# A decoder layer on eight cores: half of six output-projection chunks multiplied in plain fp32 instead of as split products

## What was changed

In the chunks `("o", 0)` to `("o", 5)`, tiles 0 and 1 (the first half) are multiplied as one plain fp32 product each, `left_whole` x raw tile; tiles 2 and 3 stay three split products each. `w_high` and `w_low` of the first half are not made. ScalarE copies the first half of the turned z to `left_whole` (f32) and the second half to `left_high`; VectorE makes `left_low` of the second half alone. The raw tile of such a chunk is loaded anew when TensorE has finished the chunk.

```diff
+WHOLE = set()
+HALF_WHOLE = {("o", g) for g in range(NG - 2)}
+PARTS = [() if chunk in WHOLE else (1,) if chunk in HALF_WHOLE else tuple(range(HALVES)) for chunk in ORDER]
...
-LOW_DONE = [HALVES * (c + 1) for c in range(NCHUNK)]
+PART_COUNT = [sum(len(parts) for parts in PARTS[:c]) for c in range(NCHUNK + 1)]
+PART_DONE = {(c, h): PART_COUNT[c] + i + 1 for c, parts in enumerate(PARTS) for i, h in enumerate(parts)}
...
+    left_whole = sb("left_whole", [P, KH * P])
...
             if c >= RAW:
 
-                sp.wait_ge(dve_low, LOW_DONE[c - RAW])
+                if len(PARTS[c - RAW]) == HALVES:
+                    sp.wait_ge(dve_low, PART_COUNT[c - RAW + 1])
+                else:
+                    sp.wait_ge(pe_chunk, c - RAW + 1)
...
-        def high(c, halves=range(HALVES)):
-
-            if c >= SPLIT:
+        def high(c, halves=None):
+
+            halves = PARTS[c] if halves is None else halves
+            if halves and c >= SPLIT:
                 act.wait_ge(pe_chunk, c - SPLIT + 1)
             for h in halves:
                 if c == 0 and h == 0:
                     act.wait_ge(ld_first, 16)
-                elif h == 0 or c == 0:
+                elif h == halves[0] or c == 0:
                     act.wait_ge(ld_raw[c % RAW], 16 * (c // RAW + 1))
...
-            act.activation(left_high[:, 0, :], ps_turn[:, :], ACT.Copy, scale=half_gnorm[:, :]).then_inc(act_zt, 1)
+            first, second = half_wide
+            if ("o", g) in HALF_WHOLE:
+                act.activation(left_whole[:, :], ps_turn[:, first], ACT.Copy, scale=half_gnorm[:, :])
+                act.activation(left_high[:, 0, second], ps_turn[:, second], ACT.Copy, scale=half_gnorm[:, :]).then_inc(act_zt, 1)
+            else:
+                act.activation(left_high[:, 0, :], ps_turn[:, :], ACT.Copy, scale=half_gnorm[:, :]).then_inc(act_zt, 1)
...
-            for h in range(HALVES) if which is None else (which,):
-                dve.wait_ge(act_high, HALVES * c + h + 1)
+            for h in PARTS[c] if which is None else (which,):
+                if h not in PARTS[c]:
+                    continue
+                dve.wait_ge(act_high, PART_DONE[c, h])
...
-            dve.scalar_tensor_tensor(out=left_low[:, 0, :], in0=ps_turn[:, :], scalar=half_gnorm[:, :],
-                                     in1=left_high[:, 0, :].bitcast(F32), op0=ALU.mult,
+            cols = half_wide[1] if ("o", g) in HALF_WHOLE else slice(0, WIDE)
+            dve.scalar_tensor_tensor(out=left_low[:, 0, cols], in0=ps_turn[:, cols], scalar=half_gnorm[:, :],
+                                     in1=left_high[:, 0, cols].bitcast(F32), op0=ALU.mult,
...
-                if k % KH == 0:
-                    wait_parts(c, k // KH)
-                parts = w_high[:, c % SPLIT, k, :], w_low[:, c % SPLIT, k, :]
-                mm = product3(pe, out, left(k), parts, first and k == 0, last and k == KT - 1)
+                if k // KH in PARTS[c]:
+                    if k % KH == 0:
+                        wait_parts(c, k // KH)
+                    parts = w_high[:, c % SPLIT, k, :], w_low[:, c % SPLIT, k, :]
+                    mm = product3(pe, out, left(k), parts, first and k == 0, last and k == KT - 1)
+                else:
+                    if k % KH == 0:
+                        pe.wait_ge(ld_raw[c % RAW], 16 * (c // RAW + 1))
+                    mm = pe.matmul(out, left(k), raw[:, c % RAW, k, :], start=first and k == 0, stop=last and k == KT - 1)
...
-                return left_high[:, slot, k * P:(k + 1) * P], left_low[:, slot, k * P:(k + 1) * P]
+                cols = slice(k * P, (k + 1) * P)
+                if (kind, g) in HALF_WHOLE and k < KH:
+                    return left_whole[:, cols]
+                return left_high[:, slot, cols], left_low[:, slot, cols]
```

More of the change, by code:

```diff
@@ L986, in wait_parts @@
         def wait_parts(c, h):
-            pe.wait_ge(dve_low, LOW_DONE[c] - (h == 0))
+            pe.wait_ge(dve_low, PART_DONE[c, h])
         def multiply(kind, g, out, left, first, last, amid={}):
```

## The computation

```python
x = x + attn(layernorm(x))        # linear attention with decay
x = x + xattn(layernorm(x), ctx)  # cross attention with softmax, 32 heads
x = x + ffn(layernorm(x))         # 16 experts, top 2, and a shared expert

# the end of attn, where the change acts:
y = (y_intra + y_inter).reshape(B, H, L, D).transpose(0, 2, 1, 3)
y = y / sqrt(mean(y * y, axis=-1) + RMS_EPS) * gnorm_w
gate = (hidden_states @ Wg.T).reshape(B, L, H, D)
z = y * (gate * sigmoid(gate))
return z.reshape(B, L, H * D) @ Wo.T     # Wo: 512 x 4096
```

## Baseline

| | |
|---|---|
| time before, median of 3 runs | 302.32 us (301.96 to 304.35) |
| profiled execution | 301.81 us, span 299.5 us on the core of the page, 297.4 to 299.9 us on all |
| busy: TensorE, VectorE, ScalarE | 282.8 us (94%), 273.4 us (91%), 239.3 us (80%) |
| GpSimd | 50.6 us (17%) |
| DMA | 82.31 MB, mean 275 GB/s |
| `w_low` on VectorE, 128x1024 (half a chunk) | x150, 190.9 us, mean 1316 ns |
| `w_high` on ScalarE, 128x1024 (half a chunk) | x150, 149.6 us, mean 1061 ns |
| `ps_out` products, three lines of `product3` | x76 each, mean 424, 394 and 395 ns |
| `left_high` from `ps_turn` on ScalarE, 128x512 | x8, mean 689 ns |
| load of a gate chunk, 1 MB, issue to landing | median 7.0 us |

### Its profile

How to read it: one execution, slowest core, us unless ns; L and a number is a source line. 1 busy time by engine, 2 the same in 40 slices (tenths; PEclk the granted TensorE clock), 3 DMA queues, 4 the chain that set the end, 5 groups by cost and what they waited for, 6 DMA issues and landing times.

```text
span 299.5 us, 4272 instructions; the slowest of 8 cores (297.4 to 299.9 us)
## 1 busy us (share of the span) xinstructions
PE 282.8 (94%) x1411; PEld 224.3 (75%) x1411; DVE 273.4 (91%) x423; ACT 239.3 (80%) x447; POOL 50.6 (17%) x44
## 2 busy tenths in 40 slices
PE   6897999999999999998998999999999999689996
PEld 2575777877777877886687888888888867568885
DVE  2499799999999999998998989999999989999992
ACT  4389698879779779995989998987987776967850
POOL 1031034504415315210020110110110000000000
PEclk9999799999999999999999999999999999999999
DMA  6999999888768888999699999999988783869801
GB/s 159 287 355 341 364 301 298 278 275 279 288 222 257 293 265 262 293 309 315 246 300 303 336 337 335 349 320 315 294 286 271 277 281 118 304 227 297 321 1 35
DMA packets 13414, 82.31 MB, mean 275 GB/s; under 512 B 1744, under 2 KB 2256, under 8 KB 3920
## 3 DMA queue, kind: packets, MB, share of 16 engines
q1 hardware_dynamic: 13392, 82.04, 83.0%
HBM read 81.77 MB, written 0.26 MB: 274 GB/s over the span
## 4 chain that ended last, share of the span: by engine, by line
PE 56%; DVE 26%; ACT 7%; DMA 6%; issue 4%; SPq 1%; ACTq 0%; DVEq 0%
DVE w_low L588 15%; PE ps_proj L117 9%; PE ps_proj L119 9%; PE ps_proj L118 9%; PE ps_out L117 5%; PE ps_out L119 5%; PE ps_out L118 5%; PE ps_turn L1073 4%; DMA raw<-in_v 4%; ACT w_high L311 3%; DMA raw<-in_xq 2%; PE ps_y L1184 2%; PE ps_score L1173 2%; PE ps_y L1133 2%; PE ps_side L1073 1%
## 5 line engine op out<-in xcount | busy, mean ns | idle before, releaser
L588 DVE TENSOR_TENSOR w_low<-raw,w_high 128x1024 fp32r<-128x1024 f32 x150 | 190.9, 1316 | 7.3 <-ACT w_high L311 7.2
L311 ACT ACTIVATE w_high<-raw 128x1024 fp32r<-128x1024 f32 x150 | 149.6, 1061 | 11.0 <-DMA raw<-in_k 3.3
L117 PE MATMUL ps_proj<-w_high,xt_high 128*128 128x512 f32 x152 | 67.6, 445 | 3.2 <-DVE w_low L588 1.6
L119 PE MATMUL ps_proj<-w_high,xt_low 128*128 128x512 f32 x152 | 61.6, 405 | 0.0
L118 PE MATMUL ps_proj<-w_low,xt_high 128*128 128x512 f32 x152 | 61.4, 404 | 0.0
L117 PEld LDWEIGHTS ps_proj<-w_high,xt_high 128*128 128x128 f32 x152 | 29.8, 196 | 13.5 <-issue 4.1
L118 PEld LDWEIGHTS ps_proj<-w_low,xt_high 128*128 128x128 f32 x152 | 30.0, 197 | 6.9 <-issue 1.7
L119 PEld LDWEIGHTS ps_proj<-w_high,xt_low 128*128 128x128 f32 x152 | 29.8, 196 | 7.0
L117 PE MATMUL ps_out<-w_high,left_high 128*128 128x512 f32 x76 | 32.2, 424 | 0.8 <-DVE left_low L748 0.8
L119 PE MATMUL ps_out<-w_high,left_low 128*128 128x512 f32 x76 | 30.0, 395 | 0.0
L118 PE MATMUL ps_out<-w_low,left_high 128*128 128x512 f32 x76 | 30.0, 394 | 0.0
(11 more groups left out here) (205 smaller groups left out, 420.9 us busy)
## 6 DMA issues: line engine op xcount, KB each, us to landing
raw<-in_gu SPq DMA_DIRECT2D x10, 1024.0 KB, 6.7
raw<-in_q SPq DMA_DIRECT2D x8, 1024.0 KB, 7.3
raw<-in_gate SPq DMA_DIRECT2D x8, 1024.0 KB, 7.0
raw<-in_o SPq DMA_DIRECT2D x8, 1024.0 KB, 6.0
raw<-in_xk SPq DMA_DIRECT2D x8, 1024.0 KB, 7.6
raw<-in_xv SPq DMA_DIRECT2D x8, 1024.0 KB, 7.7
raw<-in_xq SPq DMA_DIRECT2D x8, 1024.0 KB, 8.1
raw<-in_xo SPq DMA_DIRECT2D x8, 1024.0 KB, 7.7
```

Source lines behind the costliest of these rows:

```text
L117: pe.matmul(out, lh, rh, start=first, stop=False)
L119: return pe.matmul(out, ll, rh, start=False, stop=last)
L311: act.activation(w_high[:, c % SPLIT, half(h), :], raw[:, c % RAW, half(h), :], ACT.Copy).then_inc(act_high, 1)
L588: dve.tensor_tensor(w_low[:, c % SPLIT, half(h), :], raw[:, c % RAW, half(h), :], w_high[:, c % SPLIT, half(h), :].bitcast(F32), ALU.subtr ...
```

## Measured

The edit cost 1.1% of the run time.

| | before | after |
|---|---|---|
| first timing, median | 302.5 us | 306.89 us (304.10, 306.17, 307.61 and 329.11 us) |
| ratio | | 1.0108, 95% interval 1.0056 to 1.0161 |
| repeated, median | 302.68 us (23 runs) | 304.69 us (6 runs, one of 319.81 us) |
| ratio | | 1.0071, interval 1.0050 to 1.0091 |
| spans of the cores, profiled execution | 297.4 to 299.9 us | 298.8 to 302.3 us |

In some executions, whatever the kernel, the cores of a die show a lower granted clock and the time is some per cent longer, as in those of 329.11 and 319.81 us; the ratios leave these out.

What follows compares the result with a forecast made beforehand. The prediction took TensorE to bound the changed stretch, with VectorE equally full. Its terms, 2.0 - 0.8 + 0.1 = +1.3 us on 302.3, gave 303.6 us, range 301.7 to 306.2.

Steps and rivals of the forecast that it cites:

- TensorE bounds the stretch: From 36 to 120 us, where the change acts, TensorE was said to set the time, busy 83.21 of 84.00 us.
- the plain product costs it 2.0 us: In the six output chunks, one plain fp32 product replaces three split ones, +0.17 us each, twelve times: +2.0 us.
- At most 0.8 us, TensorE's visible idle time, comes back by VectorE's relief: From 36 to 120 us, VectorE sheds 7.9 us plus half of six `left_low` evictions; at most 0.8 us was to return.
- The late release was put at 0 to 1 us: Output chunk buffers free later; a load issued about 71.3 us lands at 78.3, wanted at 79.05: 0 to 1 us.
- The named way to the other side: Low parts invisibly hold up TensorE before 75 us and later; relief buys 3 us, about 301.0 us; no separate chance given.

## Looking back

### Why the prediction was right in its direction and short in its size

**The main cause.** The prediction had +1.3 us. The change costs about 2.15 us (ratio 1.0071 of 302.68 us), and two things make it up. The output chunks' raw tiles are released late, and so the load behind the last of them goes out 6 to 7 us late (112.27 us in the kernel before, 119.05 us after), just ahead of a stretch in which the loads then run full: with the release put back early the ratio fell from 1.0071 to 1.0028, so this is 1.3 us (0.4 to 2.2 us by the intervals). The late release put alone into the kernel before, with all products as they were, cost 1.0077. The rest, 0.85 us, is the plain fp32 product, which costs TensorE more than three split products: put alone into the kernel before, it gave 1.0027 (1.0003 to 1.0051).

**TensorE bounds the stretch, and the plain product costs it 2.0 us: right.** The prediction took 0.86 us against 3 x 0.23 us from the chain of waits, +0.17 us twelve times. The length of a group of four heads where only TensorE's own work sets it, its floor, went from 11.45 to 11.77 us, +0.32 us for two products, six groups: 1.9 us.

**At most 0.8 us, TensorE's visible idle time, comes back by VectorE's relief: the size came out by luck, and the merit is not the relief's.** The groups together grew by 1.18 us, so 0.8 us of the 1.95 us did come back. But it is not the 0.8 us that the prediction had counted. It came back in two groups that lay 0.58 and 0.25 us above the floor. TensorE's visible idle time there was 0.33 us; the rest was hidden in the products of the values, which took 1.15 to 1.16 us in the chain where they take 0.89 us in the other groups. The other 0.46 us of visible idle time, ahead of these groups, did not come back: a group of 12.01 us became 12.36 us, still 0.6 us above the floor. Nor was the relief needed. With the plain product alone, and VectorE doing all its old work, the groups had the same lengths (11.76 to 11.79 us, where the kernel before had 12.03 and 11.70 us). So the longer groups cover those delays by themselves. Only with the product's cost taken out did the relief shorten groups: by 0.83 us, in one profiled execution. Gain and cost were two claims on the same 0.8 us, and 8.5 us less work on VectorE bought nothing that shows beside them: with the product and the relief, the release put back early, the ratio was 1.0028, with the product alone 1.0027.

**The late release was put at 0 to 1 us, with 0.1 us in the sum: this step failed, by its size.** It measured 1.3 us within the change and 2.3 us alone (1.0077, interval 1.0057 to 1.0098). The prediction looked at one steady group: load at 71.3 us, landing at 78.3 us, wanted at 79.05 us. There it held: the load went out at 71.96 us, ScalarE waited up to 1.4 us a group for another tile, that of q, and the groups did not lengthen by it. It did not follow the release to the last group. In the steady groups of the changed kernel the DMA share is 0.79 to 0.85, so the queue empties within each group, and the delay does not add up: the gate load lands 5.7 us later than before in one group and 5.6 us later in the next. Behind the last group there is less room. In the kernel before the share is 0.96 and 0.88 from 132 to 144 and to 156 us (mean of the cores); with the change it is 1.00 and 0.98, and the delay wears off slowly: the load behind the last late tile lands 6.3 us later than before, the fifth behind it still 3.7 us, the tenth 1.5 us. With the last tile alone released late, DMA moved 165 GB/s from 108 to 120 us (277 GB/s in the kernel before) and then was full (share 1.01) from 132 to 156 us, and the stretch from the last group to the second group of the second attention grew by 0.68 us; with the other five late and the last one early it moved 326 GB/s from 108 to 120 us, and the stretch was 0.13 us shorter than before. So the price hangs on where the late tile stands, more than on how many there are. This rests on one profiled execution of each, eight cores, where two executions of one kernel differed by 0.27 us in this stretch; their times could not be compared. The Trainium skill, page "DMA: Bandwidth & Descriptors", section "Specifications", gives about 358 GB/s per core as the limit of HBM, half of the 716 GB/s of a stack. The trace is near it over longer stretches: at a DMA share of 1.01 a core moved 331 and 343 GB/s over 12 us each. Over slices of 7.5 us the profile's pages have up to 356 GB/s after and 364 GB/s before, so as short as that the figure is no sharp limit.

**The metric is the slowest core.** The late release alone lengthened that stretch by 0.94 us on the mean of the cores, but the time by 2.3 us (1.0077). In the profiled execution one core of eight had 49.8 us where the mean was 47.05 us. It was no single case: over all six executions of that kernel the longest span rose by 2.2 us on average (300.8 to 303.0 us), the mean of the cores by 1.2 us. A sum made from one core's rows can't hold such a spread.

**The named way to the other side** was that low parts hold up TensorE invisibly and the relief buys 3 us. It didn't happen: with the relief alone the groups stopped at 11.43 to 11.47 us, TensorE's floor, 0.83 us in all below the kernel before. There was waiting on VectorE that no idle time shows, but it was 0.5 us, not 3 us.

**What stays open.** The variant with the release put back early also lets TensorE's plain product wait for the split of the chunk's second half; its groups kept their 11.77 us, so no cost of this shows. The late release cost 2.3 us alone and 1.3 us within the change. Longer groups leave the loads more time, which would explain it, but this was not tried, and with intervals of 0.2% on either side of each ratio part of it may be noise. That the product's time came out at 0.85 us where the groups grew by 1.1 us goes with 0.3 to 0.4 us regained between the last group and the turn of `xn`, the input of the second attention (22.69 and 22.78 us against 23.11 us); why was not tried.

### What to carry to other kernels

Where a tuned stretch holds two engines in balance, count a relief only up to what the stretches lie above the other engine's own floor (here 0.58 and 0.25 us), not by its visible idle time, of which part is never regained and beside which part of the waiting is hidden in busy records; and strike it out if the same change lengthens the other engine's own work: both draw on that one reserve. When a buffer's release moves from an early engine to a late one, don't check the steady state alone; follow the last such buffer into the next stage, and look whether the loads there have room to catch up.

### What the runs showed of the hardware

A plain fp32 product of 128x512 moves the chain by 0.86 to 0.89 us and three split ones by 0.69 us, also amid other work, with eight cores running, at a granted clock of 1.00 (2.4 GHz). A load queue at a share of 1.01 moved 331 and 343 GB/s on one core; from 108 to 120 us a single load issued 6 us late took the rate from 277 to 165 GB/s, and the next stretches had to carry that. A wait of TensorE can stand in its records as busy time: the same eight products took 1.16 us where VectorE's result came late, and 0.89 us elsewhere. And the cores of one chip take a backlog of loads very differently: in one profiled execution each, the same stretch was 45.5 to 49.8 us with six late releases, against 45.4 to 46.4 us without.
